# Expert stage: token weights spread over a tile's rows by DMA instead of by a matrix product

## The chip, the cores and the metric

The kernel runs on one core of one Trainium2 chip. The metric is the device time of one execution in microseconds (us), and of several runs their median. TensorE is shown as PE (matrix products) and PEld (loads of the stationary operand), VectorE as DVE, ScalarE as ACT, GpSimd as POOL and SyncE as SP. SP issues most of the DMA transfers.

## The reference

The input is x with 16 batches of 128 tokens and 256 features. Four blocks follow, each as x = x + block(layernorm(x)): a cross-attention, a block of causal attention and experts, a latent cross-attention and a feed-forward block with block-wise quantized weights. The change lies in the experts of the second block, which compute, for the normalised tokens t:

```python
probs = softmax(t @ gate_w.T)              # 16 experts
topv, topi = top_k(probs, 6)               # the six largest, divided by their sum: cw, zero elsewhere
g = einsum('td,eid->eti', t, eg_w)         # 176 rows per expert
u = einsum('td,eid->eti', t, eu_w)
routed = einsum('eti,edi,te->td', silu(g) * u, ed_w, cw)
shared = silu(t @ sg_w.T) * (t @ su_w.T) @ sd_w.T     # 352 rows, weight 1
out = x + routed + shared
```

## The kernel before, in words

All 16 experts are computed for all tokens, and a token's weight for an expert, often zero, scales the inner rows. The 16 · 176 expert rows and the 352 shared ones are laid one after the other and cut into 25 tiles of 128 rows. Five tiles (SLOTS) make a pass, so there are five passes. The 2048 tokens are cut into four groups of 512 (GROUPS). A pass has 20 steps: for each group the five tiles in turn, 100 steps in all. fp32 operands are split into a high and a low part, and each product is three matmuls (`parts`, L805: high by high, high by low, low by high; lines 807 to 809).

A step goes like this. TensorE computes gate and up products into two PSUM banks (`pe_gate_up`, L951), 12 matmuls of 512 columns. Then the weights product (`pe_weights`, L966): the stationary operand has a one where an inner row belongs to an expert, the moving one holds the token weights, transposed, as high part in rows 0 to 16 and low part from row 32, 49 rows in all; the result is a bank with each token's weight in every inner row. Then the down product of the step two before (`pe_down`, L974; LAG is 2), 12 matmuls of 256 columns. ACT applies silu to the gate bank into SBUF (`act_silu`, L999). DVE multiplies it with the up bank (gated, L1031), and that with the bank of weights (inner, L1036). ACT copies inner to its high part (L1007), POOL subtracts to get the low part (`pool_low`, L1045). After five tiles the down banks hold a group's result, which DVE adds to X (`ve_add`, L1017). Every product has two banks, so a step waits for what was done with the bank two steps before.

The order of each engine's work is written out by hand. In the last five steps of a pass POOL turns the next pass's five weight tiles into high and low parts (`pool_refill_up`, L1051, `pool_refill_down`, L1061, two steps later and on into the next pass), for which SP has loaded them; a tile has 896 columns: 512 of gate and up, 256 of down and 128 of ones and zeros for the weights product.

Ahead of the passes the stage normalises Y (the second block's value after attention): DVE finds the scales, ACT applies them (L789), TensorE turns the tiles (L774), and gate logits follow. DVE works out the token weights (`gate_vector`, L886). TensorE turns them (L1152), ACT copies the four groups (L1120), DVE subtracts the low parts (L933). TensorE computes gate and up of steps 0 and 1 before it waits for these. POOL meanwhile adds all of Y to X in one instruction (L1101), which DVE awaits before its first pass.

## Time and profile before

| | |
|---|---|
| median of 3 runs | 1715.45 us (1713.07 to 1715.65) |
| the profiled execution | 1712.79 us, span 1711.0 us |
| mean granted TensorE clock | 0.954 |
| PE busy | 1548.3 us, 90% of the span |
| DVE, ACT, POOL busy | 880.2, 647.5, 647.7 us |
| expert stage, first to last down result | about 628 to 1153 us |

The span is the time from the first to the last instruction in the profile; the rest of the execution's time lies around it. Busy time is an average over stages with different limits, so the stage is read by stretches, by its waits and by its order of time. A matmul's duration in the profile is longer than its distance from the next, because matmuls are pipelined: distances between starts are what counts. The weights product is 100 matmuls of 505 ns, the high-by-high matmul of gate and up 400 of 396 ns.

### The profile page before, as it was taken

The page shows a single profiled execution, that of the slowest core. Times are in us where ns is not written, and L with a number is a line of the kernel's source. Part 1 is how long each engine was busy: PE and PEld are TensorE (multiplying, and loading weights), DVE is VectorE, ACT ScalarE, POOL GpSimd, SP SyncE. Part 2 cuts the span into 40 slices and gives each one's busy share as a digit, 9 for nine tenths or more (in the row PEclk, how much of TensorE's full clock was granted, in tenths as well). Part 3 has the DMA queues.
Part 4 walks back from the last instruction along what each step waited for, and adds up shares of the span by engine and source line. Part 5 has one row for each costly group of instructions (what it writes and reads, how often), then busy time and mean ns, then how long its engine had stood idle before and what let it go on. Part 6 is the DMA issues. An engine that isn't in the chain of part 4 may idle for free. (4 is left out here: it accounts for less than half of the span.)

```text
span 1711.0 us, 25954 instructions
## 1 busy us (share of the span) xinstructions
PE 1548.3 (90%) x9584; PEld 1335.4 (78%) x9584; DVE 880.2 (51%) x1682; ACT 647.5 (38%) x1885; POOL 647.7 (38%) x519
## 2 busy tenths in 40 slices
PE   2469999999999948999999999997899999969887
PEld 2359999989999947777777777775699999857776
DVE  6653334334337665333333333346566667668776
ACT  0335444444444423222222222224355555534443
POOL 4113431231234540254362727223244444324554
PEclk8779999999999975999999999997899999989999
DMA  5020100000000010001010100005000000000000
GB/s 202 1 103 1 74 25 26 1 26 26 1 1 1 2 54 1 1 11 44 1 54 0 54 0 0 0 2 175 1 1 1 1 0 1 2 1 10 12 9 19
DMA packets 13899, 40.43 MB, mean 24 GB/s; under 512 B 1648, under 2 KB 8112, under 8 KB 12144
## 3 DMA queue, kind: packets, MB, share of 16 engines
q1 hardware_dynamic: 12960, 36.43, 6.2%
q10 hardware_dynamic: 848, 2.76, 0.5%
q8 instruction: 60, 0.98, 0.2%
q14 instruction: 31, 0.25, 0.0%
HBM read 37.09 MB, written 2.10 MB: 23 GB/s over the span
## 5 line engine op out<-in xcount | busy, mean ns | idle before, releaser
L1048 POOL TENSOR_TENSOR in_lo<-inner,in_hi 128x512 fp32r<-128x512 f32 x100 | 128.4, 1284 | 300.1 <-ACT in_hi L1007 300.1
L1031 DVE TENSOR_TENSOR gated<-m_bank,silu 128x512 f32<-128x512 f32 x100 | 69.1, 691 | 281.3 <-PE m_bank L809 280.1
L1002 ACT ACTIVATE silu<-m_bank 128x512 f32<-128x512 f32 x100 | 59.7, 598 | 355.3 <-PE m_bank L809 355.3
L601 POOL TENSOR_TENSOR b_prob<-b_prob,b_rec 128x512 f32<-128x512 f32 x64 | 66.7, 1042 | 309.7 <-DVE b_rec L570 309.7
L807 PE MATMUL m_bank<-m_hT_hi,m_hi 128*128 128x512 f32 x400 | 158.4, 396 | 0.0
L808 PE MATMUL m_bank<-m_hT_lo,m_hi 128*128 128x512 f32 x400 | 157.9, 395 | 0.0
L809 PE MATMUL m_bank<-m_hT_hi,m_lo 128*128 128x512 f32 x400 | 157.2, 393 | 0.0
L515 ACT ACTIVATE b_prob<-b_prob,b_nmax 128x128 f32<-128x128 f32 x256 | 99.2, 389 | 85.8 <-DVE b_nmax L564 85.8
L1582 ACT ACTIVATE t_prob<-t_bank,t_nmax 128x128 f32<-128x128 f32 x256 | 90.5, 369 | 90.9 <-DVE t_nmax L1656 90.9
L807 PE MATMUL m_bank<-m_hi,in_hi 128*128 128x256 f32 x400 | 122.1, 305 | 0.2 <-POOL in_lo L1048 0.2
L809 PE MATMUL m_bank<-m_hi,in_lo 128*128 128x256 f32 x400 | 111.7, 279 | 0.0
L808 PE MATMUL m_bank<-m_lo,in_hi 128*128 128x256 f32 x400 | 111.5, 279 | 0.0
L807 PE MATMUL b_ring<-hT_hi,w_hi 128*128 128x512 f32 x256 | 106.3, 415 | 2.8 <-PEq L113 2.5
L1696 POOL TENSOR_TENSOR t_q<-t_q,t_rot 64x512 f32<-64x512 f32 x64 | 89.1, 1392 | 44.9 <-DVE t_q L1616 38.9
L809 PE MATMUL b_ring<-hT_hi,w_lo 128*128 128x512 f32 x256 | 101.0, 395 | 0.0
L808 PE MATMUL b_ring<-hT_lo,w_hi 128*128 128x512 f32 x256 | 100.5, 392 | 0.0
L560 DVE TENSOR_TENSOR b_prob<-b_sc,causal 128x512 f32<-128x512 f32 x64 | 44.2, 691 | 105.6 <-PE b_sc L442 105.2
L807 PEld LDWEIGHTS m_bank<-m_hi,in_hi 128*128 128x128 f32 x400 | 74.9, 187 | 24.7 <-issue 24.2
L533 DVE COPY v<-b_ring 128x512 f32<-128x512 f32 x64 | 44.2, 691 | 94.3 <-PE b_ring L809 94.3
L809 PEld LDWEIGHTS m_bank<-m_hT_hi,m_lo 128*128 128x128 f32 x400 | 76.2, 191 | 16.7
L807 PEld LDWEIGHTS m_bank<-m_hT_hi,m_hi 128*128 128x128 f32 x400 | 76.3, 191 | 13.2 <-ACT silu L1002 0.7
L1703 POOL TENSOR_TENSOR t_prob<-t_prob,t_rec 128x512 f32<-128x512 f32 x32 | 33.3, 1042 | 138.9 <-DVE t_rec L1627 138.9
(316 smaller groups left out, 4522.7 us busy)
## 6 DMA issues: line engine op xcount, KB each, us to landing
m_raw<-in_w_moe SPq DMA_DIRECT2D x20, 448.0 KB, 3.5
w_raw<-in_w_attn SPq DMA_DIRECT2D x6, 1024.0 KB, 5.1
fw_raw<-in_w_ffn SPq DMA_DIRECT2D x1, 3072.0 KB, 10.4
fw_raw<-in_w_moe SPq DMA_DIRECT2D x5, 448.0 KB, 9.4
X<-in_x SPq DMA_DIRECT2D x4, 512.0 KB, 13.6
fw_raw<-in_ctxT ACTq DMA_DIRECT2D x1, 2048.0 KB, 12.5
a_ctxn<-in_ctx SPq DMA_DIRECT2D x1, 2048.0 KB, 18.5
w_raw<-in_w_attn SPq DMA_DIRECT2D x1, 2048.0 KB, 16.3
```

The costliest lines, as they stand in the source:

```text
L515: act.activation(prob[:, h, b], prob[:, h, b], ACT.Exp, bias=nmax[:, j % 2, h, b:b + 1], accum_out=sums[:, j % 2, h, b:b + 1]).then_inc(ex ...
L533: ve.tensor_copy(v[:, j % 2, t:t + 2].rearrange("p t c -> p (t c)"), ring[u % RING][:]).then_inc(v_out, 1)
L560: ve.tensor_tensor(prob[:, h], sc_ps[h][:].rearrange("p (b m) -> p b m", b=GROUP), w.causal[:].unsqueeze(1).broadcast_to([P, GROUP, P]), A ...
L601: pool.tensor_tensor(prob[:, h], prob[:, h], over_groups(rec[:, j % 2, h]), ALU.mult).then_inc(norm_done, 1)
L807: pe.matmul(out, l_hi, r_hi, start=start, stop=False, skip_group_check=True)
L808: pe.matmul(out, l_hi, r_lo, start=False, stop=False, skip_group_check=True)
L809: return pe.matmul(out, l_lo, r_hi, start=False, stop=stop, skip_group_check=True)
L1002: act.activation(silu[:, i % 2], g_ps[i % 2][:], ACT.Silu).then_inc(silu_done, 1)
L1031: ve.tensor_tensor(gated[:, par], u_ps[par][:], silu[:, par], ALU.mult).then_inc(gated_done, 1)
L1048: pool.tensor_tensor(in_lo[:, i % RING], inner[:, i % 2], in_hi[:, i % RING].bitcast(F32), ALU.subtract).then_inc(in_lod, 1)
L1582: act.activation(prob[:, i % 2, h, b], sc_ps[h][:, b * P:(b + 1) * P], ACT.Exp, bias=nmax[:, i % 2, h, b:b + 1], accum_out=sums[:, i % 2, ...
L1696: pool.tensor_tensor(q[rows, i % 2, h], q[rows, i % 2, h], rot[rows, :], ALU.add).then_inc(q_sum, 1)
```

## The change

The weights product, its operands' 128 columns per weight tile and its two banks are removed. The transposed token weights, now without low parts, are stored to device memory, group by group. SP then loads for each step, five steps ahead, the weights of the experts that own the tile's 128 rows, each expert's row of 512 numbers repeated over the rows that it owns, in two transfers per step. DVE multiplies the gate bank, in which ACT has written silu in place, with these, and then the up bank with the result. The wait that frees a gate bank is now for gating, that of an up bank for inner. SP's loop over passes is written out, and the reloads of weight tiles stand between the spreads. POOL adds Y to X tile by tile, one in each of the first 16 steps. Weight tiles have 768 columns. Renamed slices (SEL to WCOLS), the declarations of semaphores and the layout on the host are left out here:

```diff
--- before.py
+++ after.py
@@ constants and MoeWeights @@
-CW_LOW = 32
-CW_ROWS = CW_LOW + EXPERTS + 1
-UP, DOWN, SEL, WCOLS = KT * P, 2 * KT * P, 2 * KT * P + D, 2 * KT * P + D + P
+CW_ROWS = EXPERTS + 1
+UP, DOWN, WCOLS = KT * P, 2 * KT * P, 2 * KT * P + D
@@ phase_moe, tiles @@
-        cwT = sb("cwT", [CW_ROWS, BATCHES * P], F32R)
-        silu = sb("silu", [P, 2, GW])
+        cw_rows = nc.dram_tensor("cw_rows", (CW_ROWS, BATCHES * P), F32, kind="Internal").ap()
+        CW_DMAS = 2
+        cwT = sb("cwT", [CW_ROWS, BATCHES * P])
+        spread_cw = sb("spread_cw", [P, SLOTS, GW])
...
-        g_ps, u_ps, c_ps, o_ps = bank[0:2], bank[2:4], bank[4:6], bank[6:8]
+        g_ps, u_ps, o_ps = bank[0:2], bank[2:4], bank[6:8]
@@ gate_vector @@
-            link(ve.memset(cw[:], 0.0))
-            for base in (0, CW_LOW):
-                ve.memset(cw[:, :, base + EXPERTS:base + EXPERTS + 1], 1.0)
+            ve.memset(cw[:, :, EXPERTS:CW_ROWS], 1.0)
...
-            for base in (0, CW_LOW):
-                last = ve.tensor_tensor(cw[:, :, base:base + EXPERTS], sel[:], spread(inv[:]), ALU.mult)
-            last.then_inc(cw_ready, 1)
-            for g in range(GROUPS):
-                ve.wait_ge(cwT_hid, g + 1)
-                cols = slice(g * GW, (g + 1) * GW)
-                low = cwT[CW_LOW:CW_ROWS, cols]
-                ve.tensor_tensor(low, cwT_ps[g][CW_LOW:CW_ROWS, :], low.bitcast(F32), ALU.subtract).then_inc(cwT_lod, 1)
+            ve.tensor_tensor(cw[:, :, 0:EXPERTS], sel[:], spread(inv[:]), ALU.mult).then_inc(cw_ready, 1)
@@ pe_gate_up @@
-            for base, out, done, free in ((0, g_ps[par], g_done, silu_done), (UP, u_ps[par], u_done, gated_done)):
+            for base, out, done, free in ((0, g_ps[par], g_done, gated_done), (UP, u_ps[par], u_done, inner_done)):
@@ pe_weights: the function and its call in pe_pass go @@
-            pe.matmul(c_ps[par][:], hi[0:CW_ROWS, j, SEL:WCOLS], cwT[:, cols], start=True, stop=True).then_inc(c_done, 1)
...
-                pe_weights(pe, it, i)
@@ act_silu @@
-            act.activation(silu[:, i % 2], g_ps[i % 2][:], ACT.Silu).then_inc(silu_done, 1)
+            act.activation(g_ps[i % 2][:], g_ps[i % 2][:], ACT.Silu).then_inc(silu_done, 1)
@@ ve_add @@
+                else:
+                    ve.wait_ge(x_plus, g * GROUP + 2 * n + 2)
@@ ve_pass @@
+                g, j = i // SLOTS, i % SLOTS
+                ve.wait_ge(cw_in[j], CW_DMAS * 16 * (it * GROUPS + g + 1))
                 ve.wait_ge(silu_done, S + 1)
+                ve.tensor_tensor(gated[:, par], g_ps[par][:], spread_cw[:, j], ALU.mult).then_inc(gated_done, 1)
                 ve.wait_ge(u_done, S + 1)
-                ve.tensor_tensor(gated[:, par], u_ps[par][:], silu[:, par], ALU.mult).then_inc(gated_done, 1)
-                ve.wait_ge(c_done, S + 1)
                 ve.wait_ge(gated_done, S + 1)
...
-                ve.tensor_tensor(inner[:, par], c_ps[par][:], gated[:, par], ALU.mult).then_inc(inner_done, 1)
+                ve.tensor_tensor(inner[:, par], u_ps[par][:], gated[:, par], ALU.mult).then_inc(inner_done, 1)
@@ pool_refill_up @@
-            pool.wait_ge(c_done, it * STEPS + STEPS - SLOTS + j + 1)
+            pool.wait_ge(u_done, it * STEPS + STEPS - SLOTS + j + 1)
             pool.wait_ge(raw_in[j], 16 * (it + 1))
-            copy_pool(pool, e, hi[:, j, SEL:WCOLS], raw[:, j, SEL:WCOLS])
@@ pool_pass and a new function @@
+        def pool_residual(pool, t):
+
+            pool.tensor_tensor(e.X[:, t], e.X[:, t], e.Y[:, t], ALU.add).then_inc(x_plus, 1)
...
+                if first and i < BATCHES:
+                    pool_residual(pool, i)
@@ new functions for SP @@
+        def sp_spread(sp, it, i):
+
+
+            g, j = i // SLOTS, i % SLOTS
+            if it == 0:
+                sp.wait_ge(cw_stored[g], 16)
+            if it > 0 or g > 0:
+                sp.wait_ge(gated_done, it * STEPS + i - SLOTS + 1)
+            first = min((it * SLOTS + j) * P // EI, EXPERTS)
+            last = min(((it * SLOTS + j + 1) * P - 1) // EI, EXPERTS)
+            split = P // 2 if first == last else last * EI - (it * SLOTS + j) * P
+            for owner, rows in ((first, slice(0, split)), (last, slice(split, P))):
+                sp.dma_start(spread_cw[rows, j], cw_rows[owner, g * GW:(g + 1) * GW].partition_broadcast(rows.stop - rows.start))\
+                    .then_inc(cw_in[j], 16)
+
+        def sp_refill(sp, it, j):
+            sp.wait_ge(down_split, (it - 2) * SLOTS + j + 1)
+            sp.wait_ge(up_split, (it - 2) * SLOTS + j + 1)
+            sp.dma_start(raw[:, j], ins["w_moe"][:, it * SLOTS + j]).then_inc(raw_in[j], 16)
@@ SP, in place of its loop over passes @@
+                for g in range(GROUPS):
+                    sp.wait_ge(cwT_out, g + 1)
+                    sp.dma_start(cw_rows[:, g * GW:(g + 1) * GW], cwT[:, g * GW:(g + 1) * GW]).then_inc(cw_stored[g], 16)
+                for it in range(PASSES):
+                    for i in range(STEPS):
+                        sp_spread(sp, it, i)
+                        if 1 <= it < PASSES - 1 and SLOTS <= i < 2 * SLOTS:
+                            sp_refill(sp, it + 1, i - SLOTS)
@@ POOL, at the stage's start @@
-                pool.tensor_tensor(e.X[:].rearrange("p t d -> p (t d)"), e.X[:].rearrange("p t d -> p (t d)"),
-                                   e.Y[:].rearrange("p t d -> p (t d)"), ALU.add).then_inc(x_plus, 1)
@@ DVE and TensorE, before the first pass @@
-                ve.wait_ge(x_plus, 1)
...
-                pe.wait_ge(cwT_lod, GROUPS)
+                pe.wait_ge(cwT_out, GROUPS)
```

## Rows read from the trace of the kernel before

**Rows 1.** Busy time by stretch: start and end, length, PE, PEld, DVE, ACT, POOL, PEclk, DMA share, GB/s.
```profile
678.00:685.00 7.00, 7.00 (x16) 4.44 (x16) 3.07 (x5) 3.18 (x6) 2.56 (x2) 0.53 0.00 0
...
780.00:880.00 100.00, 100.00 (x526) 78.95 (x525) 34.61 (x51) 23.48 (x42) 47.98 (x49) 1.00 0.11 31
```

**Rows 2.** Timeline, 803 to 809 us, one step: start us, us, engine, line, operation.
```profile
803.16 0.39 PE L809 MATMUL m_bank<-m_hT_hi,m_lo 128*128 128x512 f32 x1
...
803.42 1.28 POOL L1048 TENSOR_TENSOR in_lo<-inner,in_hi 128x512 fp32r<-128x512 f32 x1 [3.48 <-ACT in_hi L1007]
...
803.48 0.50 PE L972 MATMUL m_bank<-cwT,m_hi 49*128 49x512 f32 x1
...
803.65 0.69 DVE L1031 TENSOR_TENSOR gated<-m_bank,silu 128x512 f32<-128x512 f32 x1 [1.28 <-PE m_bank L809]
...
803.91 0.39 PE L807 MATMUL m_bank<-m_hi,in_hi 128*128 128x256 f32 x1
...
804.13 0.28 PE L808 MATMUL m_bank<-m_lo,in_hi 128*128 128x256 f32 x1
...
808.67 0.39 PE L807 MATMUL m_bank<-m_hi,in_hi 128*128 128x256 f32 x1
```

**Rows 3.** Waits in the steady steps, 685 to 1145 us: us in total, times, longest.
```profile
PEld m_bank L807 <- issue: 24.0, 97, 0.2
```

**Rows 4.** Timeline of TensorE in the attention phase, 400 to 432 us, one seam.
```profile
408.44 0.39 PE L809 MATMUL b_ring<-hT_hi,w_lo 128*128 128x512 f32 x1
408.67 0.28 PE L807 MATMUL b_ring<-w_hi,hT_hi 128*128 128x256 f32 x1
408.78 0.28 PE L808 MATMUL b_ring<-w_lo,hT_hi 128*128 128x256 f32 x1
```

**Rows 5.** Timeline at the stage's start, 625 to 712 us: POOL, DVE, ACT.
```profile
630.85 8.80 POOL L1101 TENSOR_TENSOR X<-X,Y 128x4096 f32<-128x4096 f32 x1
...
630.98 8.69 DVE L63 SCALAR_TENSOR_TENSOR m_rs<-m_nu,m_rs 128x8 f32<-128x8 f32 x1
...
643.92 0.17 DVE L63 SCALAR_TENSOR_TENSOR m_rs<-m_nu,m_rs 128x8 f32<-128x8 f32 x1
...
639.71 3.30 ACT L789 ACTIVATE m_xn<-Y,m_rs 128x256 f32<-128x256 f32 x8 [17.28 <-DVE m_rs L63]
```

**Rows 6.** Timeline at the stage's end, 1138 to 1180 us.
```profile
1146.14 1.28 POOL L1048 TENSOR_TENSOR in_lo<-inner,in_hi 128x512 fp32r<-128x512 f32 x1 [3.48 <-ACT in_hi L1007]
...
1148.02 0.28 PE L809 MATMUL m_bank<-m_hi,in_lo 128*128 128x256 f32 x1
...
1148.13 0.28 PE L807 MATMUL m_bank<-m_hi,in_hi 128*128 128x256 f32 x1
```

**Rows 7.** Instructions on the expert PSUM banks: duration ns min/median/max, first and last start.
```profile
L1031 DVE TENSOR_TENSOR gated<-m_bank,silu x100: 680/692/692, 679.0 to 1146.4; 128x512 f32<-128x512 f32 x100
```

**Rows 8.** Timeline before the first steps, 676 to 680 us: ACT, PE.
```profile
676.45 0.59 ACT L1120 ACTIVATE cwT<-m_bank 49x512 fp32r<-49x512 f32 x1 [0.26 <-PE m_bank L1152]
...
678.36 1.08 ACT L1002 ACTIVATE silu<-m_bank 128x512 f32<-128x512 f32 x2
...
679.01 0.79 PE L807 MATMUL m_bank<-m_hT_hi,m_hi 128*128 128x512 f32 x1
```

**Rows 9.** Timeline of SP's queue, 615 to 720 us.
```profile
628.90 2.39 SPq L1086 DMA_DIRECT2D m_raw<-in_w_moe  x5
```

**Rows 10.** DMA issues: queue, times, KB each, median us from issue to landing.
```profile
out_x<-X SPq DMA_DIRECT2D x16, 128.0 KB, 1.7
...
a_mask<-in_mask ACTq DMA_DIRECT2D x1, 256.0 KB, 5.2
```

**Rows 11.** Stretches of 1 us on SP, 628 to 641 us: length, PEclk, DMA share, GB/s.
```profile
636.00:637.00 1.00, 0.50 0.53 215
```

**Rows 12.** Timeline of POOL at a pass's end, 745 to 800 us.
```profile
765.92 1.30 POOL L1048 TENSOR_TENSOR in_lo<-inner,in_hi 128x512 fp32r<-128x512 f32 x1
...
771.29 1.30 POOL L1048 TENSOR_TENSOR in_lo<-inner,in_hi 128x512 fp32r<-128x512 f32 x1
```

**Rows 13.** Groups by shape: copies on POOL, busy us, mean ns, idle before.
```profile
L51 POOL TENSOR_TENSOR m_hi<-m_raw,one 128x128 fp32r<-128x128 f32 x20 | 7.9, 397 | 0.0
```

More of the change, by code:

```diff
@@ L605, in pool_pass @@
                     pool.wait_ge(moe_hi, j + 1)
-                    pool.tensor_tensor(mw.lo[:, j], moe_raw[:, j, 0:SEL], mw.hi[:, j, 0:SEL].bitcast(F32),
+                    pool.tensor_tensor(mw.lo[:, j], moe_raw[:, j, 0:WCOLS], mw.hi[:, j, 0:WCOLS].bitcast(F32),
                                        ALU.subtract).then_inc(moe_split, 1)
@@ L830, in __init__ @@
         self.hi = sb("hi", [P, SLOTS, WCOLS], F32R)
-        self.lo = sb("lo", [P, SLOTS, SEL], F32R)
+        self.lo = sb("lo", [P, SLOTS, WCOLS], F32R)
 def phase_moe(nc, e, ins, mw):
@@ L875, in phase_moe @@
         logits_done, g_shift, g_exp, g_chain, cw_ready = (sem(n) for n in ("logits_done", "g_shift", "g_exp", "g_chain", "cw_ready"))
-        cwT_done, cwT_hid, cwT_lod = sem("cwT_done"), sem("cwT_hid"), sem("cwT_lod")
+        cwT_done, cwT_out, cw_stored = sem("cwT_done"), sem("cwT_out"), [sem(f"cw_stored{g}") for g in range(GROUPS)]
+        cw_in = [sem(f"cw_in{j}") for j in range(SLOTS)]
         up_hi_split, up_split, down_hi_split, down_split = (sem(n) for n in ("up_hi_split", "up_split", "down_hi_split", "down_split"))
         raw_in = [sem(f"m_raw_in{j}") for j in range(SLOTS)]
-        g_done, u_done, c_done, silu_done, gated_done, inner_done = (
-            sem(n) for n in ("g_done", "u_done", "c_done", "silu_done", "gated_done", "inner_done"))
+        g_done, u_done, silu_done, gated_done, inner_done = (
+            sem(n) for n in ("g_done", "u_done", "silu_done", "gated_done", "inner_done"))
         in_hid, in_lod, down_done, added = (sem(n) for n in ("in_hid", "in_lod", "down_done", "added"))
@@ L964, in pe_gate_up @@
                 mm.then_inc(done, 1)
-        def pe_weights(pe, it, i):
-            S, g, j, par = it * STEPS + i, i // SLOTS, i % SLOTS, i % 2
-            cols = slice(g * GW, (g + 1) * GW)
-            if not (isinstance(it, int) and S < 2):
-                pe.wait_ge(inner_done, S - 1)
-            pe.matmul(c_ps[par][:], hi[0:CW_ROWS, j, SEL:WCOLS], cwT[:, cols], start=True, stop=True).then_inc(c_done, 1)
         def pe_down(pe, it, i):
@@ L983, in pe_down @@
                 mm = parts(pe, o_ps[b // 2][:, (b % 2) * D:(b % 2 + 1) * D], in_hi[:, i % RING, c], in_lo[:, i % RING, c],
-                           hi[:, j, DOWN:SEL], lo[:, j, DOWN:SEL], start=(j == 0 and b % 2 == 0), stop=(j == SLOTS - 1))
+                           hi[:, j, DOWN:WCOLS], lo[:, j, DOWN:WCOLS], start=(j == 0 and b % 2 == 0), stop=(j == SLOTS - 1))
             mm.then_inc(down_done, 1)
@@ L1062, in pool_refill_down @@
             pool.wait_ge(down_done, it * STEPS + STEPS - SLOTS + j + 1)
-            copy_pool(pool, e, hi[:, j, DOWN:SEL], raw[:, j, DOWN:SEL]).then_inc(down_hi_split, 1)
+            copy_pool(pool, e, hi[:, j, DOWN:WCOLS], raw[:, j, DOWN:WCOLS]).then_inc(down_hi_split, 1)
             pool.wait_ge(down_hi_split, it * SLOTS + j + 1)
-            pool.tensor_tensor(lo[:, j, DOWN:SEL], raw[:, j, DOWN:SEL], hi[:, j, DOWN:SEL].bitcast(F32),
+            pool.tensor_tensor(lo[:, j, DOWN:WCOLS], raw[:, j, DOWN:WCOLS], hi[:, j, DOWN:WCOLS].bitcast(F32),
                                ALU.subtract).then_inc(down_split, 1)
+        def pool_residual(pool, t):
+            pool.tensor_tensor(e.X[:, t], e.X[:, t], e.Y[:, t], ALU.add).then_inc(x_plus, 1)
         def pool_pass(pool, it, first=False, last=False):
@@ L1086, in _ @@
                     sp.dma_start(raw[:, j], ins["w_moe"][:, SLOTS + j]).then_inc(raw_in[j], 16)
-                with sp.Fori(2, PASSES) as it:
-                    for j in range(SLOTS):
-                        sp.wait_ge(down_split, (it - 2) * SLOTS + j + 1)
-                        sp.wait_ge(up_split, (it - 2) * SLOTS + j + 1)
-                        sp.dma_start(raw[:, j:j + 1], ins["w_moe"][:, ds(it * SLOTS + j, 1)]).then_inc(raw_in[j], 16)
+                for g in range(GROUPS):
[6 more added lines that the diff above has]
+                            sp_refill(sp, it + 1, i - SLOTS)
             @block.gpsimd
@@ L1119, in _ @@
                     act.wait_ge(cwT_done, g + 1)
-                    act.activation(cwT[:, g * GW:(g + 1) * GW], cwT_ps[g][0:CW_ROWS, :], ACT.Copy).then_inc(cwT_hid, 1)
+                    act.activation(cwT[:, g * GW:(g + 1) * GW], cwT_ps[g][0:CW_ROWS, :], ACT.Copy).then_inc(cwT_out, 1)
                 act_pass(act, 0, first=True)
@@ L2368, in layouts @@
     down = rows(i["L0_ffn_ed_w"].transpose(0, 2, 1), i["L0_ffn_sd_w"].T).transpose(1, 0, 2)
-    owner = np.minimum(np.arange(TILES * P) // EI, EXPERTS)
-    rows_of = np.arange(P)[:, None]
-    sel = ((rows_of == owner[None]) | (rows_of - CW_LOW == owner[None])).astype(np.float32).reshape(P, TILES, P)
-    w_moe = np.concatenate([*up, down, sel], axis=2)
+    w_moe = np.concatenate([*up, down], axis=2)
     wo = i["L0_ffn_wo"].reshape(PAIRS, 2, P, D).transpose(2, 0, 1, 3)
```

## Prediction

> **What bounds the kernel now.** I read the stretches of the span first, then the waits inside the stretch that the change touches, then single steps in order of time.
>
> In the middle of the expert stage TensorE is busy for all 100 us of a 100 us window at full granted clock, while DVE is busy 34.6, ACT 23.5 and POOL 48.0 of them [rows 1]. So whatever TensorE no longer issues there comes off the time, until another engine needs a whole step. A step lasts 808.67 − 803.91 = 4.76 us, from one down product to the next [rows 2].
>
> The step has one expensive seam. The last gate/up matmul starts at 803.16, the 49-row weights product at 803.48, the first down matmul at 803.91 and the second at 804.13: 0.97 us from the first to the last of these [rows 2]. The waits view says why part of it looks idle: the weight loads of the first down matmuls had 24.0 us of "issue" before them, over 97 steps [rows 3]. In the attention phase the same change of form, 512 columns to 256, but between two full 128-row products, takes 408.78 − 408.44 = 0.34 us [rows 4].
>
> The second place is the stage's beginning. The residual addition runs on POOL from 630.85 for 8.80 us, and a DVE step on eight elements per row, which began at 630.98, lasts 8.69 us: until POOL is done. The same line takes 0.17 later, and ACT waited 17.3 us for that result before it could scale the tiles that TensorE was waiting for [rows 5]. So this addition, on an engine that nobody seems to need, is on the path.
>
> **The change, part by part.**
>
> *The weights product goes.* Each step's seam falls from 0.97 us to the 0.34 of the attention seam [rows 2, 4], a gain of 0.63: the product's own slot, the exposed weight loads on both sides, and the late second down matmul. Could the wait ahead of the down product keep part of it? At the stage's end one down product follows another, with a wait for its low part that POOL had delivered by 1146.14 + 1.28 = 1147.42; the seam at 1148.02 to 1148.13 shows no gap [rows 6]. A wait already satisfied costs nothing there. Steps 2 to 99 are counted, 98 × 0.63 = **−61.7 us**; the first two belong to the start, below. The new step is 4.13 us.
>
> *The residual by tiles.* The 8.80 us operation leaves the path. DVE's 8.69 becomes 0.17, everything behind it moves up: **−8.5 us** [rows 5]. Its sixteen parts, 8.80/16 = 0.55 us each, run on POOL in the first pass, where POOL has a product of 1.28 in a step of 4.13 [rows 2]. Would they hold up DVE as the large one did? The gating products, with one operand in PSUM, take 680 to 692 ns in all 100 cases [rows 7], one of them, at 803.65, wholly under the POOL subtraction from 803.42 to 804.70 [rows 2]. The spread weights take silu's place as the SBUF operand, so that form stays. Cost: none.
>
> *The start of the stage.* Now the last of four copies of the transposed weights ends at 676.45 + 0.59 = 677.04, silu of step 0 starts at 678.36, and the gate product of step 2 at 679.01, after two weights products [rows 8]. After the change that product waits for the gating of step 0, which waits for two transfers through device memory: SP issues the last store, then the two halves of the spread. Five issues took 2.39 us, 0.48 each [rows 9], so the second half is issued at about 678.0; a 128 KB store lands in 1.7 us [rows 10], so at 679.7; gating adds 0.69 [rows 7]: 680.4. I take 680.5, **+1.5 us**. From below, the silu chain alone (678.36 + 0.6 + 0.7) gives 679.7, +0.7; from above, a 256 KB broadcast of one row, at the start of the kernel beside large loads, took 5.2 us [rows 10], which gives +5. I take the end near the store, because at this moment nothing else is being loaded. Four low-part subtractions on DVE, one of two products of the weights and a clearing of the weights' tile go as well; the transfers replace them on the path, so they count as nothing. TensorE runs this restart at a granted clock of 0.53 [rows 1], near the lower of its two levels (1.2 of 2.4 GHz), after waiting for these weights; it will wait again, and I leave that cost as it is.
>
> *The spreads after that.* Each step moves 256 KB and costs SP two issues, about 1 us of 4.13. Five weight tiles of 448 KB, issued in 2.39 us from 628.90 on [rows 9], are still moving in the slice from 636 to 637 us at half of their rate, 215 GB/s [rows 11], and done by 637: 8 us for 2.2 MB. Transfers overlap, and 256 KB at that rate are about 1 us. They are asked for five steps ahead. Queued behind a wait of SP are only further spreads and the weight reloads, which are needed ten steps after their place in the order. Behind DVE's new wait stand its second product and the X additions; TensorE would stall two steps later, when it needs that bank. At five steps' lead I count nothing. The bounds are in the rivals.
>
> *Other waits that move.* A gate bank is free only after gating rather than after silu, 0.8 us later, and an up bank after the second product; TensorE comes back to a bank two steps later. Silu written to PSUM, the loss of a 49-row copy in the refills, shorter weight tiles: all on engines with more than half of each step free [rows 1]. Nothing.
>
> *POOL at a pass's end.* Here is the cover that could go. In three steps of each refill POOL's work lasts 771.29 − 765.92 = 5.37 us; the copy of the selection columns, 0.40 of it, goes [rows 12, 13], leaving 5.0 against a step of 4.13: it falls behind 0.87 per step, 2.6 after three. The low part is finished at 803.42 + 1.28 = 804.70 and needed at 808.67 [rows 2], 3.97 early; two seams lie between its beginning and that moment, so about 1.2 of this goes and 2.8 is left. It just holds: **0**, with up to 4 × 2.6 = 10.4 us over four refills if the spare time is not there.
>
> *Sum* against the profiled execution, 1712.8 us: − 61.7 − 8.5 + 1.5 = 1644.1. The median of the runs, 1715.45, lies 2.7 above it; against that the sum gives 1646.8. I say **1646**.
>
> **The rivals.**
>
> *POOL becomes the bound at the pass ends* (chance 0.09). For it: 2.8 us to spare against 2.6 needed. Against it: neither side is worse than worked out. 1647 to 1657 us.
>
> *The seam stays* (0.05). If not the 49 rows but the wait before the down product exposes the weight load, 0.25 (24.0/97) and about 0.1 of the second matmul's delay remain, the gain is 0.28 a step or 27 us, and the time 1680. The end of the stage [rows 6] speaks against it. The Trainium skill (TensorEngine Tiling, Tiling Modes) says that a change between tiling modes drains the engine; by that rule, if 49 rows are run in another mode, the drain goes with them and the sum stands. No row names the mode.
>
> *DVE's 8.69 us is not POOL's doing* (0.03). Then only the product goes: about 1654. The two ends agree to 0.02 us [rows 5], so this is unlikely.
>
> *The two halves of a spread follow one another* (0.03). Each half is a transfer of its own, and if the second begins only when the first has landed, a step waits for both. By the store row, 1.7 us each [rows 10], they take 3.4, less than a step, and nothing is lost; by half of the broadcast row, 2.6 each, 5.2. Between these, at 2.15 each, a step lasts 4.3 and the time is 1646 + 98 × 0.17 = 1663. The overlapping loads [rows 9, 11] speak against it. The Trainium skill has this rule (DMA: Bandwidth & Descriptors, Rules for kernel authors: transfers to disjoint partition halves serialize, one transfer over all partitions is better); an estimate from its fixed 2.0 us (Anatomy of one DMA) and 128 KB at its 436 GB/s would be 2.3 us a half, 4.6 a step and 1692 us.
>
> *Slower: the spreads can't keep up* (0.05). The place is DVE's wait for a step's weights: 128 rows read one 2 KB row of device memory, and if a pair occupies the transfers for as long as the broadcast of rows 10, 5.2 us, without overlap, five steps of lead are used up and each step lasts 5.2: 1646 + 98 × 1.07 = 1751. It turns slower than before from 4.13 + 69/98 = 4.83 us a pair. Against it: that broadcast's 5.2 us is a latency beside other large loads.
>
> **How the numbers follow.** My forecast has 0.75: 1712.8 − 61.7 − 8.5 with the start at +0.7 to +5, 0.02 per step either way on the seam, and the 2.7 us between profile and median, 1641 to 1651. With the POOL case and the one without DVE's gain that is 0.87; the range reaches to these: **1640 to 1658**. The rest lies far off on both sides and is left out. The bound of 0.2% is 3.4 us, about what a measurement of this kernel can tell from no change. Forecast, POOL, seam, stall and halves are all faster, 0.95; of the last rival 0.01 falls within 0.2% and 0.04 beyond.
>
> **What would show it.** Right: a step of 4.13 us, no "issue" group ahead of the down weight loads, the down product's first two starts 0.11 apart; DVE's step at 630.98 at 0.17 and the gate stage 8.5 us earlier; the gate product of step 2 about 3.5 us after the last copy of the transposed weights, where it is 2.0 now; TensorE without waits on DVE. Wrong: TensorE waiting for POOL's low part at pass ends (POOL case); weight loads with 0.25 of idle time (seam); gating waiting for transfers throughout (spreads). A step over 4.76 with idle TensorE would refute the whole.

## The result, and the profile after

The changed kernel takes 1626.66 us (median of 4 runs, 1625.08 to 1631.97), the kernel before 1714.26 in the same comparison: a ratio of 0.9496, with a 95% interval from 0.9480 to 0.9512. The forecast was 1646 us with a range of 1640 to 1658: the right direction, but some 19 us too little, and the time lies outside the range.

The two profiled executions (1712.79 and 1625.19 us) differ by 87.60 us. Cut at four moments that both traces show, the difference is:

| stretch | before, us | after, us | difference | forecast |
|---|---|---|---|---|
| start of the kernel to the first load of the expert stage | 628.04 | 606.41 | −21.63 | 0 |
| from there to the gate product of step 2 | 50.97 | 45.65 | −5.32 | −8.5 + 1.5 |
| from there to the end of the last addition to X | 474.05 | 413.44 | −60.61 | −61.7 |
| the rest, with what lies around the span | 559.73 | 559.69 | −0.04 | 0 |

The moments are the issue of the stage's first load, the gate product of step 2 ([rows 8], and 652.06 below) and the end of the last addition to X. Of the kernel before:

```profile
628.04 0.34 SPq L1082 DMA_DIRECT2D ln<-in_ln  x1
...
1151.64 1.42 DVE L1024 TENSOR_TENSOR X<-m_bank,X 128x512 f32<-128x512 f32 x2 [3.79 <-PE m_bank L809]
```

Of the kernel after:

```profile
606.41 0.34 SPq L1094 DMA_DIRECT2D ln<-in_ln  x1
...
1064.08 1.42 DVE L1010 TENSOR_TENSOR X<-m_bank,X 128x512 f32<-128x512 f32 x2 [3.79 <-PE m_bank L809]
```

The third row is what the prediction was mainly about. One seam and one step in the timeline of the kernel after, TensorE and DVE (compare [rows 2]):

```profile
747.26 0.69 DVE L1018 TENSOR_TENSOR gated<-m_bank,spread_cw 128x512 f32<-128x512 f32 x1 [2.69 <-ACT m_bank L986]
...
747.58 0.40 PE L809 MATMUL m_bank<-m_hT_hi,m_lo 128*128 128x512 f32 x1
747.81 0.28 PE L807 MATMUL m_bank<-m_hi,in_hi 128*128 128x256 f32 x1
...
747.93 0.28 PE L808 MATMUL m_bank<-m_lo,in_hi 128*128 128x256 f32 x1
...
751.96 0.28 PE L807 MATMUL m_bank<-m_hi,in_hi 128*128 128x256 f32 x1
```

The seam is 747.93 − 747.58 = 0.35 us where it was 0.97, the step 751.96 − 747.81 = 4.15 where it was 4.76. DVE waits for ACT's silu, not for a transfer.

The second row holds a gain and a loss. The gain: DVE's six small norm steps of line 63 now all take 0.17 us (kernel after; duration min/median/max in ns); [rows 5] had 8.69 us for one of them.

```profile
L63 DVE SCALAR_TENSOR_TENSOR m_rs<-m_nu,m_rs x6: 166/166/168, 608.2 to 613.8; 128x8 f32<-128x8 f32 x6
```

The loss is at the first steps. In the timeline of the kernel after, 640 to 653 us (compare [rows 8]), the cw tile (the token weights on DVE), the four stores and the first spreads stand like this:

```profile
640.75 0.42 DVE L926 TENSOR_TENSOR cw<-g_sel,inv 128x256 f32<-128x256 f32 x1
...
642.62 2.78 SPq L1101 DMA_DIRECT2D cw_rows<-cwT  x4
...
644.57 0.59 ACT L1133 ACTIVATE cwT<-m_bank 17x512 f32<-17x512 f32 x1 [0.27 <-PE m_bank L1164]
...
645.53 8.65 SPq L1083 DMA_DIRECT2D spread_cw<-cw_rows  x14
...
651.22 0.69 DVE L1018 TENSOR_TENSOR gated<-m_bank,spread_cw 128x512 f32<-128x512 f32 x1 [10.04 <-DMA spread_cw<-cw_rows]
...
652.06 0.77 PE L807 MATMUL m_bank<-m_hT_hi,m_hi 128*128 128x512 f32 x1 [7.52 <-DVE gated L1018]
```

The last copy of the turned weights ends at 645.16 and the gate product of step 2 starts 6.90 us later; before it was 679.01 − 677.04 = 1.97. Fewer rows are now turned, so the fairer count is from the end of the cw tile, at 641.17 us. In the kernel before that end is at 673.46:

```profile
672.70 0.76 DVE L927 TENSOR_TENSOR cw<-g_sel,inv 128x256 f32<-128x256 f32 x2
```

Counted so, it is 5.55 us before and 10.89 after: 5.34 more.

The first row of the table was in nobody's sum. It comes from the cross-attention at the kernel's start, where DVE scales sixteen tiles a_xn (L328), in two groups of eight, and POOL splits the attention weights (L142, L145) when they have landed. Timeline of the kernel before, DVE and POOL, 10 to 50 us:

```profile
14.40 1.41 DVE L280 BATCH_NORM_STATS2 a_st<-X 128x6 f32<-128x256 f32 x4 [5.18 <-DMA X<-in_x]
...
26.95 21.15 DVE L328 TENSOR_SCALAR a_xn<-X,a_mv,a_rs 128x256 f32<-128x256 f32 x8
27.41 10.86 POOL L142 TENSOR_SCALAR w_hi<-w_raw 128x2048 fp32r<-128x2048 f32 x2 [17.47 <-DMA w_raw<-in_w_attn]
...
38.24 9.06 POOL L145 TENSOR_TENSOR w_lo<-w_raw,w_hi 128x2048 fp32r<-128x2048 f32 x2
```

And the same of the kernel after:

```profile
12.16 1.41 DVE L280 BATCH_NORM_STATS2 a_st<-X 128x6 f32<-128x256 f32 x4 [3.28 <-DMA X<-in_x]
...
24.72 2.67 DVE L328 TENSOR_SCALAR a_xn<-X,a_mv,a_rs 128x256 f32<-128x256 f32 x8
27.28 10.70 POOL L142 TENSOR_SCALAR w_hi<-w_raw 128x2048 fp32r<-128x2048 f32 x2 [17.67 <-DMA w_raw<-in_w_attn]
```

Eight scalings, one every 0.33 us, take 2.67 us in the second trace and 21.15 in the first, where POOL began 0.46 us after DVE. In the second the load of X that DVE waits for came 2.24 us earlier, and they were over, at 27.39, when POOL had only just begun. That reading is a guess from two traces until something is moved on purpose.

### The profile page after: what moved, and what is told of

It reads as the page before. It is cut to its first block and busy times, and to the rows that moved or that the text cites. A ratio compares the mean times of both kernels' runs of the same rounds, so it can differ in the third digit from the quotient of the medians.

```text
span 1623.4 us, 25865 instructions
## 1 busy us (share of the span) xinstructions
PE 1481.2 (91%) x9484; PEld 1318.7 (81%) x9484; DVE 851.0 (52%) x1675; ACT 646.7 (40%) x1885; POOL 640.9 (39%) x514
## 3 DMA queue, kind: packets, MB, share of 16 engines
HBM read 61.66 MB, written 2.24 MB: 39 GB/s over the span
## 5 line engine op out<-in xcount | busy, mean ns | idle before, releaser
L1018 DVE TENSOR_TENSOR gated<-m_bank,spread_cw 128x512 f32<-128x512 f32 x100 | 69.1, 691 | 227.1 <-ACT m_bank L986 217.1
L986 ACT ACTIVATE m_bank<-m_bank 128x512 f32<-128x512 f32 x100 | 58.1, 582 | 296.5 <-PE m_bank L809 296.4
L807 PE MATMUL m_bank<-m_hi,in_hi 128*128 128x256 f32 x400 | 111.9, 280 | 0.0
L808 PEld LDWEIGHTS m_bank<-m_hT_lo,m_hi 128*128 128x128 f32 x400 | 76.0, 190 | 12.2
```

The source lines that it names most:

```text
L807: pe.matmul(out, l_hi, r_hi, start=start, stop=False, skip_group_check=True)
L808: pe.matmul(out, l_hi, r_lo, start=False, stop=False, skip_group_check=True)
L986: act.activation(g_ps[i % 2][:], g_ps[i % 2][:], ACT.Silu).then_inc(silu_done, 1)
L1018: ve.tensor_tensor(gated[:, par], g_ps[par][:], spread_cw[:, j], ALU.mult).then_inc(gated_done, 1)
```

## The experiments

The theory after the result: the 21.6 us are a collision of DVE and POOL of the kind seen in [rows 5], whose outcome a race between two loads decides; the seam went as forecast; the start of the stage lost 5.3 us, not 1.5, to the place of the first spreads on SP's queue. The rivals: the early gain is a matter of loads and not of POOL; the seam was the product itself and not its 49 rows; the loss at the start is the transfers' own time.

An edit that adds lines moves the line numbers of its run.

**b_wait: the kernel before, POOL held back.**

```diff
                 pool.wait_ge(w_in, 16)
+                pool.wait_ge(ln_out, GROUPS)
                 for n in range(2):
```

> The kernel before, with one wait more: GpSimd begins its split of the attention weights (L142, L145) only when VectorE has written all sixteen a_xn tiles (L328). Theory: of the 87.6 us that lie between the two profiled runs, 21.6 come from the cross-attention at the start, where in before the last eight scalings by VectorE took 21.15 us because GpSimd's split began 0.46 us after them, while in after they were done in 2.67 us, just ahead of it. Then the eight scalings take about 2.7 us here too, the split starts at about 29.7 us instead of 27.4, and the run takes 1692 to 1698 us, about 20 less than before. Rival: the early loss has another cause, the load of X for example, which a wait on GpSimd does not touch; then the time stays within 3 us of before (1711 to 1718), or rises by the 2 us by which the split is later.

Measured: 1693.5 us against 1714.42, ratio 0.9891 (0.9861 to 0.9920). The timeline of b_wait, 24 to 50 us:

```profile
26.79 2.67 DVE L329 TENSOR_SCALAR a_xn<-X,a_mv,a_rs 128x256 f32<-128x256 f32 x8
...
29.62 10.69 POOL L143 TENSOR_SCALAR w_hi<-w_raw 128x2048 fp32r<-128x2048 f32 x2 [19.87 <-DVE a_xn L329]
```

DVE starts as late as in before (26.79 us for 26.95), since the load of X is as late, but now needs 2.67 us. A wait added to an idle engine takes 20.9 us off, with nothing of the change in it: the collision is shown, and it is POOL's doing, not the load's.

**a_wait: the same wait in the kernel after.**

> The kernel after, with the same wait of GpSimd for all sixteen a_xn tiles ahead of its split. Theory of the collision: in after the scalings are over at 27.39 us and the split begins at 27.28, so the wait changes almost nothing: 1624 to 1630 us. Rival: the start of after owes its 21 us to something else and the later split costs attention its weights: up to some us more (1630 to 1635).

Measured: 1628.65 us, 0.9511 (0.9484 to 0.9537). Nothing is left to gain there.

**a_collide: the collision put into the kernel after.**

```diff
                     ve.wait_ge(ln_ready, half + 1)
+                    if half == 1:
+                        ve.wait_ge(w_in, 16)
```

> The kernel after, with one wait more on VectorE: ahead of the scaling of the last eight a_xn tiles it waits for the load of the attention weights, which is what GpSimd's split waits for. Nothing else is changed, so the two engines now begin side by side, as in before. Theory of the collision: the eight scalings take about 20 us instead of 2.7, and the run takes 1643 to 1650 us, close to the time that was forecast for the change. Rival: VectorE only starts some 2.6 us later and is not held: 1626 to 1631 us.

Measured: 1650.57 us, 0.9635 (0.9607 to 0.9663): with the collision left in, the change would have come out 4.6 us above the forecast of 1646. Timeline of a_collide, 24 to 50 us:

```profile
27.08 10.73 POOL L142 TENSOR_SCALAR w_hi<-w_raw 128x2048 fp32r<-128x2048 f32 x2 [17.72 <-DMA w_raw<-in_w_attn]
27.09 21.14 DVE L330 TENSOR_SCALAR a_xn<-X,a_mv,a_rs 128x256 f32<-128x256 f32 x8 [2.55 <-DMA w_raw<-in_w_attn]
```

A wait that should cost DVE 2.5 us costs the kernel 22 (1650.57 − 1628.65).

**a_hbm and a_hbm_again: who decides the race?** The kernel after, with the expert weights 896 columns wide in device memory, as before.

```diff
...
-            sp.dma_start(raw[:, j], ins["w_moe"][:, it * SLOTS + j]).then_inc(raw_in[j], 16)
+            sp.dma_start(raw[:, j], ins["w_moe"][:, it * SLOTS + j, 0:WCOLS]).then_inc(raw_in[j], 16)
...
-    w_moe = np.concatenate([*up, down], axis=2)
+    w_moe = np.concatenate([*up, down, np.zeros((P, TILES, P), np.float32)], axis=2)
```

The two other loads of these weights read the same 768 columns.

> The kernel after, but the expert weights lie in device memory as in before, 896 columns to a tile of which 768 are loaded. It asks why the second load of X (512 KB) was there at 12.1 us in after and at 14.4 us in before, which decided whether VectorE's scalings came ahead of GpSimd's split. Theory of the layout in device memory: the load comes at about 14.4 us again, the scalings collide with the split and take about 21 us: 1644 to 1650 us. Rival: it is something else in the program (addresses in the chip's own memory, the sync engine's program): 1624 to 1630 us, scalings in 2.7 us.

> The kernel a_hbm once more (after, with the expert weights 896 columns wide in device memory). Its two runs gave 1649.3 us, with the collision in the trace, and 1626.8. Theory: the place of the arrays in device memory moves the second load of X near the point where the race turns, so that the runs fall in two heaps, one at 1647 to 1651 us, one at 1624 to 1630. Rival: one of the two times was a stray, and the runs lie in one heap.

Measured: 1649.34 and 1626.75 us in a_hbm; 1649.81 as the median of five runs in a_hbm_again (1647.95 to 1651.18). Timeline of a_hbm_again:

```profile
14.98 1.41 DVE L280 BATCH_NORM_STATS2 a_st<-X 128x6 f32<-128x256 f32 x4 [5.27 <-DMA X<-in_x]
...
27.55 21.22 DVE L328 TENSOR_SCALAR a_xn<-X,a_mv,a_rs 128x256 f32<-128x256 f32 x8
27.90 10.73 POOL L142 TENSOR_SCALAR w_hi<-w_raw 128x2048 fp32r<-128x2048 f32 x2 [17.45 <-DMA w_raw<-in_w_attn]
```

Six of seven runs have the time of a collision, and nothing but the width of the weights in device memory was put back: by dropping the 128 selection columns of each tile the change moved the second load of X. In every trace with 768 columns that load lets DVE begin at 12.0 to 12.7 us, in every one with 896 at 14.2 to 15.0. POOL gains next to nothing by it: its split begins at 27.41 us before and 27.28 after, so nearly all of DVE's 2.24 us count in the race. Why the place matters to the load of X was not found. One run of a_hbm came out ahead, so the width does not decide alone; that run has no trace. None of the 30 runs of the kernel before, with the same width, lies under 1706 us.

**a_again: the kernel after, once more.**

> The kernel after, unchanged, for comparison with the three that run beside it, and to see whether its early scalings ever collide with GpSimd's split. If it always comes out ahead: all runs from 1622 to 1634 us. If that is chance: some run near 1648 us.

Measured: 1633.27 us (1632.14 to 1635.32), 0.9551 (0.9533 to 0.9569), 6.6 us more than in the first comparison. Its timeline shows the race won by less:

```profile
24.95 7.72 DVE L328 TENSOR_SCALAR a_xn<-X,a_mv,a_rs 128x256 f32<-128x256 f32 x8
...
27.08 10.81 POOL L142 TENSOR_SCALAR w_hi<-w_raw 128x2048 fp32r<-128x2048 f32 x2 [17.49 <-DMA w_raw<-in_w_attn]
```

POOL came before the last of the eight scalings, and that one waited for one POOL instruction: 7.72 − 2.67 = 5.05 us. The expert stage began 7.6 us later than in the first trace of the same kernel (its gate load at 614.37 for 606.80); what the other 2.5 us are was not traced. So a collision costs by degrees. The last scaling began 0.14 us behind POOL here, and 0.3 ahead of it in the first trace: the first 5 of the 21 us hang on a fraction of a microsecond, all of them on the 2.2 us that the wide array moves.

**b_full: the weights product on all 128 rows, in the kernel before.**

```diff
-        cwT = sb("cwT", [CW_ROWS, BATCHES * P], F32R)
+        cwT = sb("cwT", [P, BATCHES * P], F32R)
...
+            ve.memset(cwT[:].bitcast(F32), 0.0)
             ve.memset(pre[0][:], 0.0)
...
-            pe.matmul(c_ps[par][:], hi[0:CW_ROWS, j, SEL:WCOLS], cwT[:, cols], start=True, stop=True).then_inc(c_done, 1)
+            pe.matmul(c_ps[par][:], hi[:, j, SEL:WCOLS], cwT[:, cols], start=True, stop=True).then_inc(c_done, 1)
...
```

> The kernel before, its weights product made over all 128 rows instead of 49: the tile cwT has 128 rows, filled with zeros by VectorE ahead of the stage's gates, and the selection columns are read on 128 rows (rows 49 to 127 are zero). The number of products, their columns and all waits stay. Theory of the form: a good part of the 0.63 us that a step lost came from the change between products over 49 and over 128 rows; then the step falls from 4.76 to about 4.36 us (the product's own 512 columns, about 0.21 us, stay) and the run takes 1670 to 1685 us. Rival: the loss was the product itself and the waits beside it, whatever its rows; then the step stays at 4.70 to 4.77 and the time within 5 us of before.

Measured: 1675.05 us, 0.9787 (0.9757 to 0.9817). One seam in the timeline of b_full:

```profile
806.73 0.39 PE L809 MATMUL m_bank<-m_hT_hi,m_lo 128*128 128x512 f32 x1
...
806.96 0.40 PE L973 MATMUL m_bank<-cwT,m_hi 128*128 128x512 f32 x1
...
807.20 0.28 PE L807 MATMUL m_bank<-m_hi,in_hi 128*128 128x256 f32 x1
...
807.31 0.28 PE L808 MATMUL m_bank<-m_lo,in_hi 128*128 128x256 f32 x1
```

The seam is 0.58 us for 0.97, and a step 4.37 (gating at 802.86 and 807.23) for 4.76. With every product and every wait still there, the rows alone were worth 0.39 us a step; the product itself is the other 0.22 (4.37 − 4.15). The same matmul took 500 ns on 49 rows [rows 2] and 397 (median of 100) on 128. The waits view agrees. In the steady steps of the kernel before it lists, besides [rows 3], this (us in total, times, longest):

```profile
PEld m_bank L972 <- issue: 33.8, 96, 0.4
```

In b_full, 685 to 1102 us, neither group is there. That the product took its time anyway is refuted for two thirds of the gain. The Trainium skill (TensorEngine Tiling, Tiling Modes) says that a change of tiling mode drains the engine; the 0.39 us agree with that, though no row names the mode.

**b_residual: the residual by tiles, in the kernel before.**

```diff
...
                 pool_low(pool, it, i)
+                if first and i < BATCHES:
+                    pool.tensor_tensor(e.X[:, i], e.X[:, i], e.Y[:, i], ALU.add).then_inc(x_plus, 1)
...
-                pool.tensor_tensor(e.X[:].rearrange("p t d -> p (t d)"), e.X[:].rearrange("p t d -> p (t d)"),
-                                   e.Y[:].rearrange("p t d -> p (t d)"), ALU.add).then_inc(x_plus, 1)
...
```

DVE's waits for the addition go with it, to the additions that need them.

> The kernel before with one part of the change alone: GpSimd adds the residual in sixteen tiles during the first pass, not in one piece ahead of it. Forecast of the prediction: minus 8.5 us, VectorE's 8.69 us in the norm (L63) fall to about 0.17. From the traces of before and after, another 1.8 us, since TensorE then waits less ahead of the stage's first transposes and does them at the full clock. 1703 to 1707 us. Rival: VectorE's long instruction is not GpSimd's doing, or the stall comes back behind the sixteen tiles: 1712 to 1716 us.

Measured: 1705.43 us against 1713.31, 0.9957 (0.9942 to 0.9971), 7.9 us less. DVE's step takes 0.17 us, and TensorE's idle time ahead of the first transposes is 6.62 us; its granted clock in 635 to 641 us is 0.70, not the full one that was expected (timeline of b_residual):

```profile
633.73 0.17 DVE L63 SCALAR_TENSOR_TENSOR m_rs<-m_nu,m_rs 128x8 f32<-128x8 f32 x1
...
635.69 3.37 PE L774 MATMUL m_bank<-ident,m_xn 128*128 128x128 f32 x16 [6.62 <-ACT m_xn L789]
```

**a_start: group 0 first on SP's queue.**

```diff
                     sp.dma_start(cw_rows[:, g * GW:(g + 1) * GW], cwT[:, g * GW:(g + 1) * GW]).then_inc(cw_stored[g], 16)
+                    if g == 0:
+                        for i in range(SLOTS):
+                            sp_spread(sp, 0, i)
...
-                        sp_spread(sp, it, i)
+                        if it > 0 or i >= SLOTS:
+                            sp_spread(sp, it, i)
```

> The kernel after, its start of the stage in another order on the sync engine's queue: the token weights of group 0 are stored, and the ten spreads of the first five steps are issued as soon as they have landed, ahead of the stores of groups 1 to 3; all the rest is as before. In after the first spread is issued at 645.53 us, behind the fourth store, although group 0's store was issued at 642.62; TensorE then waits 7.52 us for the first gated tile. Theory: the place in the queue is what made the start of the stage cost 5.3 us more and not 1.5. Then the first spread is issued at about 644.8 us or a little earlier, TensorE's wait falls by 1 to 3.5 us, and the run takes 1622 to 1626 us, 0.06 to 0.2% less than after. Rival: the spreads land 4 to 5 us after their issue however they stand in the queue, ten of them in flight at once; then under 1 us is gained.

Measured: 1625.07 us (1623.30 to 1629.56), 0.9502 (0.9485 to 0.9518), which can't be told from the kernel after. The trace tells more than the median (timeline of a_start, 642 to 650 us):

```profile
642.47 0.31 SPq L1101 DMA_DIRECT2D cw_rows<-cwT  x1
...
645.32 5.42 SPq L1083 DMA_DIRECT2D spread_cw<-cw_rows  x10
648.86 0.69 DVE L1018 TENSOR_TENSOR gated<-m_bank,spread_cw 128x512 f32<-128x512 f32 x1 [7.71 <-DMA spread_cw<-cw_rows]
...
649.70 0.77 PE L807 MATMUL m_bank<-m_hT_hi,m_hi 128*128 128x512 f32 x1 [6.57 <-DVE gated L1018]
```

The ten spreads are now issued in 5.42 us, where fourteen took 8.65, and the first gated tile comes 3.54 us after the first issue where it came after 5.69; the gate product of step 2 follows the end of the cw tile after 8.54 us instead of 10.89. So 2.35 of the lost 5.34 us were the queue. The first issue hardly moved (645.32), because the store's landing was seen only 2.85 us after its issue; those 2.85 and the 3.54 behind them are what the way through device memory cost here, where nothing covers it.

**a_dma4: every spread in four transfers.**

```diff
-        CW_DMAS = 2
+        CW_DMAS = 4
...
-            for owner, rows in ((first, slice(0, split)), (last, slice(split, P))):
+            for owner, rows in ((first, slice(0, split // 2)), (first, slice(split // 2, split)),
+                                (last, slice(split, (split + P) // 2)), (last, slice((split + P) // 2, P))):
```

> The kernel after with every spread in four transfers in place of two: twice as many issues on the sync engine's queue (800 for 400), the same bytes. Theory: in the steady part the spreads are hidden, four steps or 16 us ahead of their use, and only the start of the stage shows them: 2 to 6 us more at the start, nothing in the 98 steps behind it, 1628 to 1634 us in all, step still 4.15 us. Rival: the queue is near its limit, 8 issues of some 0.45 us or more in a step of 4.15 us, so that VectorE waits for spreads in every step: over 1640 us.

Measured: 1630.59 us (1624.96 to 1633.01), 0.9518 (0.9495 to 0.9542). Timeline of a_dma4:

```profile
745.23 0.69 DVE L1018 TENSOR_TENSOR gated<-m_bank,spread_cw 128x512 f32<-128x512 f32 x1 [2.66 <-ACT m_bank L986]
745.95 1.69 SPq L1084 DMA_DIRECT2D spread_cw<-cw_rows  x4
...
749.39 0.69 DVE L1018 TENSOR_TENSOR gated<-m_bank,spread_cw 128x512 f32<-128x512 f32 x1 [2.68 <-ACT m_bank L986]
```

The step is 4.16 us, DVE waits for silu only, and even the start costs no more: 10.80 us from the cw tile to the gate product for 10.89, so the expected 2 to 6 us there were wrong. Most of the 64 KB pieces land 2.1 us after issue (median); four of them end to end would be 8.4 us, twice the step. They overlap, and the spreads have room to spare. This goes against the rule of the Trainium skill (DMA: Bandwidth & Descriptors, Rules for kernel authors) as the prediction read it, with a whole landing time for each half; whether the halves share the same bandwidth, no run here shows.

**a_silu: silu in a tile of its own again.**

```diff
...
-            act.activation(g_ps[i % 2][:], g_ps[i % 2][:], ACT.Silu).then_inc(silu_done, 1)
+            act.activation(silu[:, i % 2], g_ps[i % 2][:], ACT.Silu).then_inc(silu_done, 1)
...
-                ve.tensor_tensor(gated[:, par], g_ps[par][:], spread_cw[:, j], ALU.mult).then_inc(gated_done, 1)
+                ve.tensor_tensor(gated[:, par], silu[:, par], spread_cw[:, j], ALU.mult).then_inc(gated_done, 1)
```

> The kernel after, with silu written to a tile of its own in the chip's memory as in before, the bank it came from held as long as in after. The prediction put this part of the change at nothing. Theory: ScalarE's silu takes 598 ns again for 582 and VectorE's product does not come later, since TensorE sets the step: within 2 us of after (1624 to 1632 us), step 4.15. Rival: reading the PSUM bank twice was worth time: over 1632 us, or under 1622.

Measured: 1636.39 us (1631.76 to 1640.75), 0.9574 (0.9545 to 0.9602), 3.1 us above a_again, measured beside it, although in its trace the early race was won outright (all scalings in 2.68 us). The four runs lie in two pairs, near 1632.6 and near 1640; the trace is of the lower pair. From the first gating to the last addition it needs 422.8 us, the kernel after 414.3. The groups say why. First a_silu: its gating product, and then who waited for whom in 700 to 1060 us (us in total, times, longest):

```profile
L1019 DVE TENSOR_TENSOR gated<-silu,spread_cw x100: 681/693/1639, 649.0 to 1065.1; 128x512 f32<-128x512 f32 x100
```

```profile
PE m_bank L807 <- POOL in_lo L1036: 6.0, 4, 1.6
```

Then the gating product of the kernel after (compare [rows 7]):

```profile
L1018 DVE TENSOR_TENSOR gated<-m_bank,spread_cw x100: 672/692/693, 651.2 to 1058.8; 128x512 f32<-128x512 f32 x100
```

With one operand in PSUM it never takes over 693 ns, whatever POOL does. With both in SBUF, the chip's own memory, it takes up to 1639, and POOL grows longer with it at the pass ends (its subtraction up to 1754 ns for 1305), where TensorE then waits four times: 6.0 us. By the starts of the gating products, the four pass ends cost 7.5 of the 8.5 us and the first steps the other 1.0. So silu in PSUM, which the prediction put at nothing, saves nothing against before, but it keeps the gating product in the form with one operand in PSUM, and without that the spread weights would have cost 8.5 us, by this one trace.

**a_best: a_start, POOL's wait, and step 2 in free banks.**

```diff
...
+        def banks(it, i):
+            third = isinstance(it, int) and it == 0 and i == 2
+            return (bank[4], bank[5]) if third else (g_ps[i % 2], u_ps[i % 2])
...
+                    for back in {3: (0,), 4: (1, 2)}.get(i, ()):
+                        pe_down(pe, it, back)
...
+                pe.wait_ge(cwT_out, 2)
+                pe_gate_up(pe, 0, 2)
...
```

> The kernel of a_start (group 0 stored and its spreads issued ahead of the other stores) with two more edits. GpSimd's split waits for VectorE's sixteen a_xn tiles, as in a_wait: no collision by chance. And the gate and up products of step 2 go to the two banks that the turned token weights leave (4 and 5), so TensorE makes them while it would wait for the first gated tile; the first three down products follow one step later. Theory: TensorE's wait ahead of the first gated tile was 6.57 us in a_start, of which one step's gate and up products (about 2.8 us) now fill a part: 1620 to 1624 us, some 5 us less than after in the same call. Rival: what is gained ahead of the first gated tile is lost again at the first down product, which waits for in_lo of step 0 on GpSimd: no less than a_start, 1623 to 1627 us.

Measured: 1626.04 us (1624.35 to 1627.84), 0.9505 (0.9488 to 0.9523); a_again, measured beside it on the same chip, 1633.27. That is 7.2 us less than the kernel after, and no run of the two overlaps. Most of it is the wait, which makes the early part safe (expert stage at 608.75 us for 614.37). From the end of the cw tile to the last addition a_best needs 421.3 us, a_start 422.1, the kernel after 424.3: the free banks gave 0.75 us and not 2.8, since TensorE waits again, one product later, for the second gated tile:

```profile
655.54 0.47 PE L808 MATMUL m_bank<-m_hT_hi,m_hi 128*128 128x512 f32 x1 [4.30 <-DVE gated L1027]
```

## Why the prediction was wrong, and where it was right

*The sum* failed, in a term that it did not have: what stands ahead of the expert stage was put at nothing, and no reason was given. It was made as though all ahead of the expert stage stood still, and 21.6 of the 87.6 us came from there. b_wait takes 20.9 us off the kernel before by undoing the collision alone, a_collide puts 22 onto the kernel after, and a_hbm ties the outcome to the width of the weights array. The mechanism was in the prediction: it found a DVE step on small operands held for as long as POOL ran [rows 5], and went no further. A group of eight scalings with 21.15 us beside its twin with 2.67 stood in the same trace, 600 us earlier, with POOL's start 0.46 us behind it. A rival "the race at 27 us turns", at −20 us, could have been worked out from that row, and a range that took it in would have reached 1626.66; that the width of the weights array turns it stands in no row of before.

Without that term the sum would have come close, in part by luck. Against the three traced differences its terms miss by +1.1 us (product), −2.2 (residual) and +3.8 (start), 2.8 together, and the last two partly cancel.

*The weights product goes* was right: −0.63 a step forecast, 60.61/98 = 0.62 measured, and the step 4.15 for 4.13. The rival that the seam stays fell: no "issue" group is left ahead of the down products. And b_full splits the gain into 0.39 for the change of rows and 0.22 for the product.

*The residual by tiles* was right in size: DVE's step went from 8.69 to 0.17 us. From the stage's first load to the end of the cw tile it is 34.76 us for 45.42, 10.66 less. The 2.2 us beyond the forecast come with the same edit: in the trace of b_residual, which has nothing else of the change, that stretch is 35.13 us (630.79 to 665.92), 10.3 less than before. They go beside a TensorE that had been idle 6.62 us ahead of the stage's first transposes for 15.15 before, and that shows a granted clock of 0.73 in 611 to 617 us for 0.50 in 640 to 646 before; no run tells the clock's share apart. b_residual's median is only 7.9 lower; its stage began 2.75 us later than in the trace of before, which was not followed further.

*The start of the stage* was mis-sized: +1.5 forecast, +5.3 measured, just beyond the upper bound of +5. The text named two transfers in a row, but the sum counted one landing, 1.7 us: SP may issue the spread only when it has seen the store land, and that time is not in it. The store needed 2.85 to be seen (a_start), and from the first issue of the spreads to the gated tile it was 3.5 us in a_start and 5.7 in the kernel after, with a burst of further spreads in the queue: "nothing else is being loaded" was wrong, since the change itself issues ten spreads there.

*The spreads*, counted at nothing, cost nothing in the steady part (a_dma4, even with twice the issues). *POOL at a pass's end* held, as worked out. POOL's low parts follow each other at 5.01 us there (timeline of the kernel after):

```profile
727.92 1.29 POOL L1035 TENSOR_TENSOR in_lo<-inner,in_hi 128x512 fp32r<-128x512 f32 x1
...
732.93 1.29 POOL L1035 TENSOR_TENSOR in_lo<-inner,in_hi 128x512 fp32r<-128x512 f32 x1
```

Three such steps fit into the spare time, and no wait of TensorE is in the trace. a_silu shows how thin that cover was: a little more on POOL, and TensorE waits.

## What to carry to other kernels

Ask of every group of equal instructions in a trace whether one of them is many times longer than its twin, anywhere in the span: such a stall may hang on a race, and a change that only moves arrays can turn it. Where two engines must not meet, order them with a wait: in the kernel after it cost nothing that shows (a_wait), in the kernel before it was worth 20.9 us, in a_best most of 7.2. And a change that moves an operand into SBUF should be read for what else the reading instruction already takes from there.

## What the runs showed of the hardware

DVE's scaling from SBUF to SBUF (404 to 411 ns alone) and its small step with two operands there were held for whole POOL instructions: the longest scaling took 5453 ns, POOL's instruction beside it 5.4 us, and in a_again exactly one was held. It goes the other way too. In a_dma4 and a_start, where the last scaling began 0.02 and 0.04 us behind POOL's start as the profile gives it, the scaling is not longer and POOL's instruction is, 5657 and 5662 ns for 5364 in the kernel after; at 0.14 us, in a_again, it is the scaling, 5449. POOL's spans are rough in the profile, so the order within 0.1 us is not sure. Products with one operand in PSUM were not held in any of the 100 cases. The Trainium skill (SBUF — State Buffer, Who interferes with whom) says that DVE and GpSimd share one pair of ports as a lock, which a DVE instruction with two inputs from SBUF (beside a GpSimd instruction that reads SBUF), or one in a two-port mode, needs, and which its holder keeps for the whole instruction. a_silu and L63, with two inputs in SBUF, agree with it; in a_silu the longest gating began 0.20 us behind a POOL subtraction of 1.29 us and was held for 1639 − 692 = 947 ns. For L328 the rule leaves a question open. It has one tile and two numbers per row as inputs, and no row shows it in a faster mode: another TENSOR_SCALAR of DVE over 128x256 (L1923, kernel before) takes 229 ns, L328 alone 406, as long as a product of two such tiles (0.42 us, L926). That it is held all the same is shown by the runs.

The width of one input array, 14% narrower, brought another array's second load in 2.2 us earlier. The issue of the load behind it on SP's queue (a_ctxn) took 6.9 to 7.0 us in the six traces with the wide array and 4.2 to 5.0 in the eight with the narrow one; the next issue, of the attention weights, took 6.1 to 6.2 with the wide one and 8.3 to 8.7 with the narrow one, so the queue was through them at nearly the same time (17.20 us before, 16.89 after). What in the memory makes it so stays open.
